# Edge tiles of 128 sorted edges without padding, and a table of (edge tile, node tile) pairs in a graph network

**Trace summary.** The page is one execution under the profiler, slowest core; times in us unless marked ns, Lnnn a source line. Parts: engine busy times, 40 slices in busy tenths (PEclk is TensorE's granted clock), DMA queues, the critical chain, the costliest instruction groups (busy, mean ns, idle before and its releaser), DMA issues. The chain is left out here.

```text
span 4143.4 us, 61917 instructions
## 1 busy us (share of the span) xinstructions
PE 3169.7 (77%) x11552; PEld 1457.3 (35%) x11552; DVE 2799.8 (68%) x6786; ACT 849.9 (21%) x2383; POOL 2924.8 (71%) x3047
## 2 busy tenths in 40 slices
PE   7688800799997679888588887948888791888878
PEld 6455500455553433333233333422222240222224
DVE  9899903898997745555555555847777662777766
ACT  1122200677776600000000000310000050000004
POOL 8777777677774667777677776767777675777750
PEclk8899955899999855555556656979999995999999
DMA  4222101777773533333533334327777612777763
GB/s 137 85 91 94 56 9 35 226 209 209 210 208 59 162 90 105 105 105 105 130 105 104 105 105 84 88 62 210 210 209 210 177 65 74 210 209 210 210 174 115
DMA packets 219870, 555.52 MB, mean 134 GB/s; under 512 B 65386, under 2 KB 73202, under 8 KB 219440
## 3 DMA queue, kind: packets, MB, share of 16 engines
q0 software_dynamic: 165664, 438.90, 38.6%
q1 hardware_dynamic: 54112, 115.44, 8.4%
HBM read 507.95 MB, written 46.19 MB: 134 GB/s over the span
## 5 line engine op out<-in xcount | busy, mean ns | idle before, releaser
L1341 PE MATMUL g_part<-g_rows,g_hot 128*128 128x256 f32 (+1 forms) x3328 | 1797.8, 639 | 497.3 <-DVE g_hot L1305 247.4
L1326 DVE TENSOR_TENSOR k_acc<-k_acc,g_part 128x256 f32 (+1 forms) x1664 | 922.2, 554 | 607.7 <-PE g_part L1341 591.3
L1341 PEld LDWEIGHTS g_part<-g_rows,g_hot 128*128 128x128 f32 x3328 | 642.0, 239 | 1652.8 <-DVE g_hot L1305 1029.4
L1298 POOL DMA_INDIRECT g_rows<-x,g_index x832 | 787.7, 947 | 288.9 <-PE g_part L1341 208.1
L1305 DVE TENSOR_SCALAR g_hot<-k_columns,k_rec 128x128 f32<-128x128 f32 x1254 | 445.6, 356 | 130.6 <-PE g_part L1341 68.6
L1096 PE MATMUL at_part<-at_rows,at_hot 128*128 128x512 f32 x832 | 457.3, 633 | 47.9 <-DVE at_hot L1108 20.2
L1061 POOL DMA_INDIRECT at_rows<-h_table,at_index x416 | 395.1, 950 | 139.1 <-issue 86.2
L1298 POOL DMA_INDIRECT g_rows<-x_scaled_w,g_index x416 | 393.4, 946 | 135.8 <-issue 108.1
L1298 POOL DMA_INDIRECT g_rows<-hidden_scaled,g_index x416 | 393.6, 946 | 131.2 <-issue 95.3
L633 POOL DMA_INDIRECT edges_by_dst<-fr_records,f_dst_slots x392 | 377.2, 962 | 119.5 <-issue 117.7
L1078 ACT ACTIVATE at_rows<-at_rows,gat_att 128x128 f32<-128x128 f32 x1248 | 408.4, 391 | 123.0 <-DMA at_rows<-h_table,at_index 115.2
(11 more groups left out here) (336 smaller groups left out, 3441.3 us busy)
## 6 DMA issues: line engine op xcount, KB each, us to landing
f_rows<-low_rows SPq DMA_DIRECT2D x28, 896.0 KB
x<-n_out SPq DMA_DIRECT2D x75, 256.0 KB, 2.4
g_rows<-x,g_index POOLq DMA_INDIRECT x832, 3.7
n_x<-x SPq DMA_DIRECT2D x50, 256.0 KB, 2.8
at_rows<-h_table,at_index POOLq DMA_INDIRECT x416, 3.7
g_rows<-x_scaled_w,g_index POOLq DMA_INDIRECT x416, 2.7
g_rows<-hidden_scaled,g_index POOLq DMA_INDIRECT x416, 2.7
f_x_in<-in_x SPq DMA_DIRECT2D x25, 256.0 KB, 2.8
```

Source lines behind the costliest of these rows:

```text
L1298: pool.indirect_dma_start(rows[:, n, :], None, table, bass.IndirectOffsetOnAxis(index[:, h, n:n + 1], 0)).then_inc(gathered[n], 16)
L1326: dve.tensor_tensor(here, here, part[n % RING][:, 0:width].unsqueeze(1), ALU.add).then_inc(added, 1)
L1341: pe.matmul(part[u % RING][:, 0:width], hot[:, u % RING, :], rows[:, u % BT, :], start=True, stop=True).then_inc(summed, 1)
```

**Starting point.**

| | before |
|---|---|
| time, median of 3 (lowest, highest) | 4143.4 us (4143.02, 4144.44) |
| the profiled execution: its own time, its span | 4145.18 us, 4143.4 us |
| busy: TensorE, VectorE, ScalarE, GpSimd | 77%, 68%, 21%, 71% of the span |
| granted TensorE clock, mean | 0.82 |
| GpSimd gathers: attention_sums, g1, g2, g3 with g4 | 416, 416, 416, 832 |
| window 1570 to 2050 us (g1): clock, GB/s | 0.56, 110 |
| window 2900 to 3180 us (g3): clock, GB/s | 1.00, 210 |

**Computes.**

```python
# edge_index = stack([src, dst])
# L0, attention: src gathered, summed over dst
msg = h[src] * att[:, :, None]                      # h: 3125 x 4 x 128
out = segment_sum(msg, dst, num_segments=n).reshape(n, H * C) + bias
# L1, twice (256 features each time in this kernel): src gathered, summed over dst
out = segment_sum(h[src] * norm[:, None], dst, num_segments=n_nodes)
# L2: src gathered, summed over dst (512 features)
x_neigh = segment_sum(x[row] * edge_weight[:, None], col, num_segments=n_nodes)
# L3: dst, src = edge_index: dst gathered, summed over src (512 features)
output = segment_sum(support[src] * edge_vals[:, None], dst, num_segments=input.shape[0])
```

**Patch.** The sorted edges are no longer padded: 392 edge tiles of 128 sorted edges each, and an edge tile may hold edges of several node tiles. The unit of matrix, product and addition becomes the pair of an edge tile and a node tile that meet; there is room for 391 + 25 = 416 pairs. In `attention_weights` VectorE and TensorE make a table per sort order: the node tile of each pair, how many edge tiles it needs landed (T_NEED), the buffer it reads (T_PLACE), and after which pair an edge tile's buffer is free (T_DONE). Products with a selection matrix put the records in order of pairs. `aggregate` gathers 392 times; ScalarE counts landed gathers, SyncE counts freed buffers, and TensorE loads T_NEED and T_PLACE, 8 of each per 8 pairs, into registers. `attention_sums` still gathers once per pair, 416 times; there ScalarE, TensorE and VectorE each load T_NEED to find the attention weights of the pair. `load_records` for the order by `src` becomes a load, transposes, a selection and products.

```diff
--- before.py
+++ after.py
...
-TILES_USED = (N_EDGES + NT * (P - 1)) // P
-TILES = -(-TILES_USED // (4 * BT)) * 4 * BT
+PAIRS_USED = -(-N_EDGES // P) + NT
+TILES = -(-PAIRS_USED // (4 * BT)) * 4 * BT
 TILES_PAD = TILES + 3 * BT
-TC = TILES_PAD
-SLOTS = TILES * P
+SLOTS = P * EC
 UNUSED = SLOTS + EDGES_PAD - N_EDGES
 SPAN = 512
 ROWS_T = SLOTS // SPAN
+TAIL = (SLOTS - N_EDGES) // 2
+assert TAIL * 2 == SLOTS - N_EDGES and TAIL <= P
...
-def bucket_registers(nc, engine, buckets, j):
+def registers(nc, engine, table, row, j, low, high):
     _, values = nc.values_load_multi_w_load_instructions(
-        buckets[0:1, bass.ds(j, BT)], engines=[engine], min_val=0, max_val=NT - 1,
-        skip_runtime_bounds_check_because="the node tile numbers are clamped")
+        table[row:row + 1, bass.ds(j, BT)], engines=[engine], min_val=low, max_val=high,
+        skip_runtime_bounds_check_because="the numbers are clamped, or counts of tiles and pairs")
     return values
+def at_least_one(eng, held, values):
+    for to, value in zip(held, values):
+        eng.reg_alu(to, value, 1, op=ALU.max)
+    return held
+def node_tiles(nc, engine, table, j):
+    return registers(nc, engine, table, T_NODES, j, 0, NT)
...
-                    dve.tensor_copy(records[:, :, R_LOCAL], low_i[:, :])
+                    dve.tensor_copy(records[:, :, R_LOCAL], dst[:, :])
...
+def selection(dve, k, sel, base, need, rows):
+    for i in range(SPAN // P):
+        last = dve.tensor_scalar(sel[:, i, :], need, base[0:rows, i:i + 1], None, ALU.is_equal)
+    return last
...
+                def spread(c, channel):
+                    free(c)
+                    for i in range(SPAN // P):
+                        last = pe.matmul(p_t[c % 4][:, 0:TILES], zt[:, i * P:(i + 1) * P, channel], sel[:, i, :],
+                                         start=(i == 0), stop=(i == SPAN // P - 1 and channel != R_LOCAL))
+                    if channel == R_LOCAL:
+                        last = pe.matmul(p_t[c % 4][:, 0:TILES], minus[:, :], passed[:, 0, 0:TILES], start=False, stop=True)
+                    last.then_inc(turned, 1)
...
+                c.run(dve.tensor_tensor(ends[:, :], w.starts[:, :], w.counts[:, :], ALU.add))
+                dve.tensor_copy(whole[:, 0, :], ends[:, :])
+                dve.tensor_scalar(whole[:, 1, :], ends[:, :], -1.0, None, ALU.add)
+                c.run(dve.tensor_copy(whole[:, 2, :], w.starts[:, :]))
+                c.run(dve.tensor_scalar(frac[:, :], whole[:, 0, :], P - 1, None, ALU.bitwise_and))
+                dve.tensor_copy(frac_f[:, :], frac[:, :])
+                c.run(dve.tensor_scalar(whole[:, :, :], whole[:, :, :], 7, None, ALU.arith_shift_right))
+                dve.tensor_copy(whole_f[:, :, :], whole[:, :, :])
+                c.run(dve.tensor_scalar(some[:, :], w.counts[:, :], 0.0, None, ALU.is_gt))
+                c.run(dve.scalar_tensor_tensor(number[:, :], whole_f[:, 1, :], 1.0, whole_f[:, 2, :], ALU.add, ALU.subtract))
+                dve.tensor_tensor(number[:, :], number[:, :], some[:, :], ALU.mult).then_inc(numbered, 1)
+                c.run(dve.scalar_tensor_tensor(some[:, :], frac_f[:, :], 0.0, some[:, :], ALU.is_gt, ALU.mult))
+                dve.scalar_tensor_tensor(base[:, :], k.pf[:, 0:SPAN // P], float(SPAN // P), k.columns[:, 1:1 + SPAN // P],
+                                         ALU.mult, ALU.add)
+                dve.wait_ge(numbered, 1)
+                dve.wait_ge(ranked, 1)
+                c.run(dve.tensor_tensor(upto[:, :], number[:, :], p_tab[0:NT, 0:2], ALU.add))
+                for key in range(2):
+                    at, here = k.columns[0:NT, :], slice(key, key + 1)
+                    dve.tensor_scalar(marks(0, key), at, upto[:, here], None, ALU.is_ge)
+                    dve.tensor_scalar(marks(1, key), at, upto[:, here], some[:, here], ALU.is_ge, ALU.mult)
+                    last = dve.tensor_scalar(marks(2, key), at, whole_f[:, 0, here], some[:, here], ALU.is_ge, ALU.mult)
+                last.then_inc(marked, 1)
+                for key, (table, banks) in enumerate(((dst_table, (p_tab, p_ends, p_carry)), (src_table, p_t))):
+                    dve.wait_ge(summed, key + 1)
+                    c.run(dve.scalar_tensor_tensor(need(key), k.columns[0:R, :], 1.0, banks[1][0:R, 0:TILES_PAD], ALU.add, ALU.subtract))
+                    c.run(dve.tensor_scalar(need(key), need(key), float(EC), None, ALU.min))
+                    mine, there = slice(T_NEED, T_NEED + 1), slice(T_PLACE, T_PLACE + 1)
+                    dve.tensor_copy(table[T_NODES:T_NODES + 1, :], banks[0][T_NODES:T_NODES + 1, 0:TILES_PAD])
+                    dve.tensor_copy(table[mine, :], need(key, mine))
+                    c.run(dve.tensor_scalar(place(key), need(key), float(BT - 1), None, ALU.add))
+                    dve.tensor_scalar(table[there, :], place(key, there), BT - 1, None, ALU.bitwise_and)
+                    dve.scalar_tensor_tensor(table[T_DONE:T_DONE + 1, :], k.columns[T_DONE:T_DONE + 1, :], float(2 * BT + 1),
+                                             banks[2][T_DONE:T_DONE + 1, 0:TILES_PAD], ALU.add, ALU.add).then_inc(tabled, 1)
+                selection(dve, k, sel, base, most[:, 0, 0:TILES], R).then_inc(chosen, 1)
...
+                    dve.tensor_copy(tiles(own_att, h), turned_rows(EARLY + h)).then_inc(evicted_dve, 1)
+def attention_sums(nc, k, rec, att, pairs, h_table, acc, h_all):
     RING, AHEAD = 4, 2
@@ -1072,10 +1159,12 @@
                     act.copy(index[:, b % 2, :], col(other, at + b * BT, BT)).then_inc(indexed, 1)
                 def scale(at, r):
+                    if r % BT == 0:
+                        scale.own = registers(nc, mybir.EngineType.Activation, pairs, T_NEED, at + r, 1, EC)
                     landed(act, at, r)
                     for hd in range(1, HEADS):
                         head = rows[:, r % BT, hd * C:(hd + 1) * C]
-                        last = act.activation(head, head, ACT.Copy, scale=att[:, bass.ds(at + r, 1), hd])
+                        last = act.activation(head, head, ACT.Copy, scale=att[:, bass.ds(scale.own[r % BT], 1), hd])
                     last.then_inc(scaled_act, 1)
                 def step(at, r, more):
@@ -1089,13 +1178,15 @@
             @block.tensor
             def _(pe):
                 def step(at, r, more):
+                    if r % BT == 0:
+                        step.own = registers(nc, mybir.EngineType.PE, pairs, T_NEED, at + r, 1, EC)
                     pe.wait_ge(hot_ready, at + (r + 1))
                     pe.wait_ge(scaled_dve, at + (r + 1))
                     pe.wait_ge(scaled_act, at + (r + 1))
                     pe.wait_ge(added, at + (r + 1))
                     pe.matmul(part[r % RING][:, 0:F], hot[:, r % RING, :], rows[:, r % BT, :], start=True, stop=True)
                     pe.matmul(part[r % RING][:, F:F + ATT], hot[:, r % RING, :],
-                              att[:, bass.ds(at + r, 1), 0:ATT].rearrange("p o c -> p (o c)"),
+                              att[:, bass.ds(step.own[r % BT], 1), 0:ATT].rearrange("p o c -> p (o c)"),
                               start=True, stop=True).then_inc(summed, 1)
                 pe.sem_inc(summed, 2 * BT)
@@ -1109,13 +1200,16 @@
                                       ALU.is_equal).then_inc(hot_ready, 1)
                 def scale(at, r):
+                    if r % BT == AHEAD or (isinstance(at, int) and at == 0 and r == 0):
+                        scale.first = r
+                        scale.own = registers(nc, mybir.EngineType.DVE, pairs, T_NEED, at + r, 1, EC)
                     landed(dve, at, r)
                     head = rows[:, r % BT, 0:C]
-                    dve.tensor_scalar(head, head, att[:, bass.ds(at + r, 1), 0], None, ALU.mult).then_inc(scaled_dve, 1)
+                    dve.tensor_scalar(head, head, att[:, bass.ds(scale.own[r - scale.first], 1), 0], None, ALU.mult).then_inc(scaled_dve, 1)
                 def step(at, r, more):
                     if r % BT == 0:
-                        step.tile = bucket_registers(nc, mybir.EngineType.DVE, buckets, at + r)
+                        step.tile = node_tiles(nc, mybir.EngineType.DVE, pairs, at + r)
...
-def load_records(nc, name, table, rec, words):
+def load_records(nc, k, name, source, rec, pairs):
+    R = ROWS_T
     with Scope(nc, name) as s:
-        loaded = s.sem("loaded")
+        zt = s.sb("zt", [R, SPAN, REC_SRC])
+        numbers, minus = s.sb("numbers", [T_NEED + 1, TILES_PAD]), s.sb("minus", [1, P])
+        base, sel = s.sb("base", [P, SPAN // P]), s.sb("sel", [R, SPAN // P, TILES])
+        p_need, p_row = s.ps("p_need", [P, F]), s.ps("p_row", [P, F])
+        p_field = [s.ps(f"p_field{i}", [P, F]) for i in range(2)]
+        loaded, told, spread, chosen, turned, filled, copied = (s.sem(n) for n in (
+            "loaded", "told", "spread", "chosen", "turned", "filled", "copied"))
         with nc.Block() as block:
             @block.sync
```

(164 more changed lines are left out.)

166 lines of the change are left out of this document (82 added, 84 removed).

**Predicted.** The prediction took TensorE to limit the aggregations and VectorE to bound attention_sums. It summed 4143 - 40 (g1, g2) + 31 (VectorE's load) + 15 (records) + 5 (tables) to about 4154 us, range 4075 to 4225 us.

**Effect.** New time over old: 0.9802, so faster.

The changed kernel takes 4061.1 us (median of 8 runs, 4059.2 to 4064.9) against 4143.4 us before (8 runs, 4142.0 to 4146.0): the ratio is 0.9802, 95% interval 0.9792 to 0.9813, so 82 us or 2.0% less. The spans of the profiled executions differ by as much, 4063.2 us against 4143.4 us. The forecast of 4154 us missed, on its range and on its direction.

The account below looks back on a forecast made before the run.

Parts of the forecast that it names:

- the gathers pace the aggregations at 1.25 us each: Four aggregations: GpSimd's gathers take 0.95 us with 0.30 us between; 392 instead of 416 would give back 30 us per aggregation.
- TensorE's budget: Aggregations: TensorE needs about 9.9 us per 8 pairs at 512 features, against 9.42 us available, so g3 and g4 gain next to nothing.
- 1.11 us per pair: TensorE in aggregations at 512 features: 4 instructions in 2.22 us, so 8.9 us per 8 pairs.
- pause for the register loads: TensorE in aggregations: loading 16 registers and taking a maximum of 8 estimated at 2 us, 1.1 us hidden behind the last product.
- the 0.99 us per pair: TensorE in g1 and g2 at half clock: 7.9 us per 8 pairs, 9 to 9.6 us with loads; 20 us less each.
- TensorE's loads are not free: Aggregations: loads add to TensorE's time; the strongest opposing case had them hidden behind queued products, giving 4073 us.
- a second register load on VectorE: attention_sums: a second load of 8 registers per 8 pairs leaves some 0.6 us uncovered, 52 times: 31 us more.
- VectorE bounds the stage: attention_sums: keeps 416 gathers and is bound by VectorE, at 0.70, 0.30 and 0.29 us per pair with hardly any idle time.
- The tables: New tables: mostly behind the load of the sorted records, 5 us more.
- the records of the last aggregation: Last aggregation's records: a selection and about nine products of 416 columns, some 15 us more.

**Why the prediction was wrong.**

The main cause of the outcome: GpSimd's gathers set the length of the four aggregations before and after the change, and each of them now has 392 and not 416. From first to last gather the aggregations shrank by 29.2, 29.5, 29.5 and 28.5 us, 116.7 us together. Leaving 26 of 416 gathers out of each aggregation of the old kernel, with nothing else of the change, took it from 4139.2 to 4004.3 us, 1.30 us per gather (1.24 us inside the aggregations), which shows that fewer gathers are enough. Against these 116.7 us stand 42.2 us by which the attention sums became longer, from one new register load on VectorE.

Point by point:

- That the gathers pace the aggregations at 1.25 us each, and that 24 fewer are worth 30 us per aggregation, was right (28.5 to 29.5 us).
- **The step that failed is TensorE's budget.** The forecast took 1.11 us per pair at 512 features and 0.9 to 1 us of pause for the register loads, 9.9 us per 8 pairs against 9.42 us for their gathers, and so let 512 features gain nothing and 256 features only 20 us each. The 1.11 us were read from four instructions for two pairs (2.22 us) in a stretch where TensorE kept step with the gathers: the weights of the second pair were loaded after 0.83 us of idle time, when VectorE had made its matrix, and two pairs came every 2.4 to 2.5 us as two gathers do. So they held the pace and not TensorE's own speed. In the changed kernel, where products queue up behind the pause, 13 instructions take 5.80 us, 0.89 us per pair. With a pause of 1.53 us that is about 8.7 us per 8 pairs, and it fits. The products were put 1.8 us too high per 8 pairs (8.9 against 7.1 us) and the pause 0.6 us too low, 1.2 us too much together, and that hid 58 us of gain at 512 features. At 256 features 59 us came and 40 us were forecast: the 0.99 us per pair were read at half clock (five instructions in 2.47 us), and in the changed kernel, at a granted clock of 0.74, TensorE was busy 339 us for 416 pairs, 0.82 us each. Together 117 us measured, 40 us forecast.
- That TensorE's loads are not free was right all the same. With two more loads of 8 registers in series per 8 pairs the kernel took 4363.5 us, 302 us more than the changed kernel: the change has less than two such loads to spare.
- That a second register load on VectorE lengthens the attention sums was right in cause and short in size: 31 us forecast, 42.2 us measured (524.3 to 566.5 us). Without VectorE's load alone the stage went back to 523.3 us, with the loads of ScalarE and TensorE still there. The reason given, that VectorE bounds the stage because its busy times add up to 1.29 us per pair, was not: neighbouring instructions overlap, and when nothing holds VectorE back its pairs follow at 1.00 us (additions at 903.62 and 904.63 us). The old stage too ran at the gathers' pace, 1.26 us each. What broke it was the pause of 1.84 us where the forecast had 0.6 us: with it and the older load VectorE needs 10.8 us per 8 pairs, 0.8 us more than their gathers, 52 times. That the forecast of 31 us comes near 42 us is luck in part: a pace of 1.29 us that was not there, and a pause a third of the measured one. Placing every other load of this kind 8 steps ahead of its reader brought the stage to 545.4 us, half of the loss back, with the number of loads unchanged: the moved load held VectorE for 1.2 us. Why the rest of the loss stayed and why the moved load is cheaper was not taken apart.
- The Trainium skill, page "DMA: Bandwidth & Descriptors", section "Latency and other measured facts", gives a floor of about 600 ns for a `tensor_load`. The traces here agree with it as a floor where the load stands uncovered: VectorE's pauses behind one such load of 8 registers are 1.84 to 1.94 us.
- The tables were forecast at 5 us and the first gather came 7.6 us later. For the records of the last aggregation 15 us were forecast; from the last write of the records by `src` to the first gather of the last aggregation it is 19.3 us before and 31.7 us after, 12.4 us more. It is more than made up in the stretches between the stages and the end, which with it shrank by 13.3 us together; why they shrank was not tried.

By the stages of the two traces: 7.6 + 42.2 - 116.7 - 13.3 = -80.2 us, the difference of the two spans.

**What to carry to other kernels.**

An engine's own speed is read where work has queued up in front of it, right after a stall, and not where it keeps step with a slower engine: here 1.11 against 0.89 us per pair took 58 us of gain out of the forecast, which ended at 11 us slower. A load of 8 registers inside a loop was a pause of 1.2 to 1.9 us for VectorE where it stood uncovered, and cost ScalarE and TensorE nothing in the same stage: give it to an engine with that much room, and try it ahead of its reader; every other load moved 8 steps up gave 21 us of 42. And count the pacing engine's instructions first: 24 gathers fewer were worth 29 us in every aggregation, whatever stood behind them.

**What the hardware showed beyond that.**

What one load of 8 registers costs VectorE depends on where it stands: 1.77 to 1.94 us idle right ahead of the instruction that reads it and one instruction behind another load, 1.24 to 1.34 us with its reader 8 steps away, and for the load of the node tiles' numbers, whose reader stands two or three instructions behind, 0.15 to 0.21 us in one half of the loops of 16 pairs and up to 0.65 us in the other, with or without another load near it. In this last case an addition of 0.70 us runs just ahead of the load. The part of each condition was not taken apart.

The granted TensorE clock in the two aggregations with 256 features, a mean over stretches at half and at full clock, rose from 0.56 and 0.61 to 0.74 in both, although TensorE was busy for less of the time (454 of 519 us before, 339 of 489 us after, in the first of them). The work now comes in bursts of 8 pairs with a pause, where it was evenly spread. The gathers kept their 1.25 us each before and after; why the clock rose, and whether TensorE would still fit under the gathers without it, was not tried.

The first three conversions of the new tables on VectorE, 25x2 numbers each, stand in the trace with 10.7 to 10.9 us each, all ending together at 673.1 us, where the next ones of the same size take 0.1 to 0.2 us. Most of it falls into the wait for the sorted records, which lasted 21.4 us in the old kernel. Its cause is open.
